# Local attention by whole tiles in plain fp32 on row halves, with the projection of v between the weighted sums

## The chip, the cores and the metric

The kernel runs on one core of a Trainium2 chip. Its time is the device time in microseconds (us) of one launch, as the median of several runs. The engines are named as in the profile: PE is TensorE (PEld its weight loads), DVE is VectorE, ACT is ScalarE, POOL is GpSimd and SP issues the DMAs. Each engine works through its own instructions in order; engines wait for each other on semaphores.

## The reference

Sixteen sequences of 128 rows and 256 columns pass a layer norm, a cross attention with 16 heads, a residual, a second layer norm, and then two equal layers (DEPTH = 2) of a local attention with a gated feed-forward. A sequence is as long as the window, so the local attention is causal attention in one tile of 128 x 128 per head. The change is only in its middle.

```
h = shift_token(x); q, k, v = split(h @ wqkv)          # 8 heads of 64
q, k = rotary_xpos(l2norm(q) * qs, l2norm(k) * ksc)
sim = einsum('bhid,bhjd->bhij', q * 8.0, k)            # where j <= i, else -max
o = softmax(sim) @ v
x = x + o @ wo
h = layer_norm(shift_token(x)) * lg + lb
a, g = split(h @ w1 + b1)
x = x + (a * gelu(g)) @ w2 + b2
```

## The kernel before

The program has three kinds of stage: the cross attention by pairs of sequences, and for each layer an attention over 16 tiles (one sequence each) and a feed-forward over 4 groups of 4 tiles. There is no scheduler: each engine has a function att_step whose body is written out by hand, and that text is the order on that engine. A step i works on four tiles at once: a = i + 2 is projected, b = i + 1 is rotated and transposed, c = i gets its scores and exponentials, d = i - 1 its output projection. The steps are issued by run_steps, most of them in a loop.

Projections are matmuls in fp32r by split_product: both operands are split into a high and a low part and three products are added (L450 to L452). For tile a, PE projects q and k (att_qk, L450 with `hT_hi`), ACT squares them and DVE sums the squares of each head (att_sums, L1250). POOL lays a floor under the sums (L1524), raises them to the power -1/2 (att_rnorm, L1527), adds the two rotary products that DVE made (att_rotate, L1236 and L1239; att_qk_sum, L1534) and scales them (att_qk_scale, L1540). PE transposes q and k of four heads into one PSUM bank (att_transpose_qk, L667).

The scores of a tile are made in two halves h of four heads. ACT copies the transposed q into qm_hi, in which each of two heads has zeros in the other's 64 rows, and k into k_hi (att_qk_hi, L857), and bf16 copies of both (att_qk_bf). DVE makes the low parts qm_lo and k_lo (att_qk_lo, L1080). att_guess (L677, L679) multiplies the bf16 copies and adds the causal mask, DVE takes the largest of each row from it (att_max, L1268, buffer nm), and att_scores adds three fp32r products of all 128 rows and 256 columns and minus that maximum by bf16 matmuls (scores_less_max, L457 to L462). ACT takes the exponential (att_exp, L953), POOL clears what is above the diagonal (att_mask, L1545), ACT and DVE split E into two fp16 parts p1 and p2 (att_p1, L857; att_p2, L1080), and PE forms the weighted sums (att_weighted, L704 to L706). DVE divides them (att_normalise, L1278 and L1281, buffer O), PE transposes O (att_transpose_o, L716), ACT and DVE split it (att_oT), PE multiplies it with wo (att_output, L450 with `OT_hi`), and DVE adds it to y_all (att_residual, L1293).

The next tile's input is transposed by att_transpose_y (L634) and split by att_hT on ACT and DVE. Beside this the feed-forward's weights are split 272 columns a step: high on ACT (weights_high), low on POOL (L1562). Each layer's feed-forward begins with ffn_up, which needs zf_lo of its first group.

Of the kernel before, what the change touches and what calls it, by code (L numbers as in the profile page):

```python
# [7 lines left out]
B, S, D = 16, 128, 256  # L8
P = 128
# [9 lines left out]
PAIRS = B // 2  # L19
# [40 lines left out]
class Signals:  # L60


    def __init__(self, sem):
# [23 lines left out]
        self.qm_zeros_made = sem("qm_zeros_made")  # L87
# [62 lines left out]
        self.qk_hi_ready = sem("qk_hi_ready")  # L150
        self.qk_lo_ready = sem("qk_lo_ready")
# [57 lines left out]
def program(nc, x, ctx, wx, bx, bv, bo, watt, scales, rot, wffn, lng, b1, consts, select, out):  # L209
# [46 lines left out]
    neg_half = sb("neg_half", [P, H * 2])  # L256
    causal = sb("causal", [P, 4, P], bf16)
# [29 lines left out]
    sx("beside_masked", [P, 4608])  # L287
# [29 lines left out]
    sa("set_off", [P, 592])  # L317
# [6 lines left out]
    qm_hi = [[sa(f"qm_hi{i}{h}", [P, 2, 2, P], f32r) for h in range(2)] for i in range(2)]  # L324
    qm_lo = [[sa(f"qm_lo{i}{h}", [P, 2, 2, P], f32r) for h in range(2)] for i in range(2)]
# [121 lines left out]
    def _(pe):  # L447
# [1249 lines left out]
```

## Time and profile before

| what | value |
|---|---|
| median of 3 runs | 816.59 us (814.41 to 818.35) |
| the profiled execution's own time | 818.16 us |
| its span in the trace | 816.4 us |
| PE busy, share of the span | 743.0 us, 91% |
| DVE busy | 607.0 us, 74% |
| ACT busy | 446.3 us, 55% |
| POOL busy | 461.7 us, 57% |
| mean granted TensorE clock | 0.982 |

The trace is of the profiled execution, whose time is 1.6 us above the median. Busy shares are averages over stages that differ: the attention of a layer, its feed-forward and the cross attention each have to be read by themselves. A matmul's row begins when it starts and its duration reaches to the end of its pipeline, so the price of one in a stream is the distance between starts.

### The profile page before, as it was taken

The numbers are of one execution on the slowest core, as the hardware profiler recorded it, in microseconds if no ns is written. First come the engines' busy times: TensorE is split into PE (matmuls) and PEld (weight loads), VectorE is DVE, ScalarE is ACT, GpSimd is POOL, SyncE is SP. The second block draws the span as 40 slices with busy tenths as digits, with TensorE's granted clock in tenths as the row PEclk, the third lists the DMA queues.
The fourth block names the chain that finished last, engine by engine and source line by source line (L and its number), as shares of the span: only waits on it lengthen the run. The fifth ranks groups of instructions, "written<-read, shape, count | busy, mean of one in ns | idle before, by whom it ended". The sixth has DMA issues, their size and how long they took to land. (4 is left out here: it accounts for less than half of the span.)

```text
span 816.4 us, 18474 instructions
## 1 busy us (share of the span) xinstructions
PE 743.0 (91%) x6448; PEld 613.7 (75%) x6448; DVE 607.0 (74%) x1281; ACT 446.3 (55%) x896; POOL 461.7 (57%) x532
## 2 busy tenths in 40 slices
PE   3799999877999999997899998899999998799998
PEld 2678887665877777786688886677778787588887
DVE  4456767557899999998555746899999999566543
ACT  2333443325777777776344533776776776443332
POOL 2323443238898989993034425898898997022030
PEclk9899999999999999999999999999999999999999
DMA  8100000110000000000300020000000000000000
GB/s 302 63 16 16 14 13 0 56 56 1 5 5 6 6 3 6 7 5 7 109 1 0 0 110 1 1 7 5 6 4 5 6 5 7 8 17 13 26 26 26
DMA packets 12592, 19.85 MB, mean 24 GB/s; under 512 B 928, under 2 KB 11648, under 8 KB 11904
## 3 DMA queue, kind: packets, MB, share of 16 engines
q1 hardware_dynamic: 12544, 19.21, 6.8%
q8 instruction: 30, 0.49, 0.3%
q14 instruction: 18, 0.15, 0.1%
HBM read 15.03 MB, written 2.10 MB: 21 GB/s over the span
## 5 line engine op out<-in xcount | busy, mean ns | idle before, releaser
L1527 POOL TENSOR_TENSOR rnorm<-ss,neg_half 128x8 f32<-128x8 f32 x64 | 106.9, 1670 | 6.2 <-POOL ss L1524 1.8
L450 PE MATMUL bank<-att_hi,hT_hi 128*128 128x512 f32 x188 | 82.8, 441 | 6.4 <-DVE hT_lo L1080 6.2
L1534 POOL TENSOR_TENSOR qk<-qk_a,qk_b 128x512 f32<-128x512 f32 x60 | 76.9, 1281 | 0.0
L928 ACT ACTIVATE squares<-bank 128x512 f32<-128x512 f32 x62 | 37.0, 597 | 72.6 <-PE bank L452 71.1
L862 ACT ACTIVATE x_E<-bank_set 128x1024 f32<-128x1024 f32 x32 | 31.0, 1021 | 80.8 <-PE bank_set L537 80.8
L452 PE MATMUL bank<-att_hi,hT_lo 128*128 128x512 f32 x188 | 74.9, 399 | 0.0
L451 PE MATMUL bank<-att_lo,hT_hi 128*128 128x512 f32 x188 | 74.6, 397 | 0.0
L1133 DVE TENSOR_REDUCE x_nm<-bank_set 128x8 bf16<-128x1024 f32 x32 | 37.7, 1219 | 43.4 <-PE bank_set L521 43.4
L1540 POOL TENSOR_TENSOR qk<-qk,rnorm 128x512 f32<-128x512 f32 x64 | 66.7, 1043 | 2.9
L1467 POOL TENSOR_SCALAR rstd<-mv 128x2 f32<-128x2 f32 x16 | 3.1, 192 | 105.2 <-DVE mv L1100 56.9
L1080 DVE TENSOR_TENSOR qm_lo<-bank,qm_hi 64x256 fp32r<-64x256 f32 x128 | 53.6, 419 | 11.3 <-ACT k_hi L857 10.4
L1545 POOL TENSOR_SCALAR_AFFINE_SELECT E<-E 128x512 f32<-128x512 f32 x64 | 41.1, 642 | 25.9 <-ACT E L953 25.9
L857 ACT ACTIVATE p<-E 128x512 f16<-128x512 f32 x64 | 40.3, 630 | 28.1 <-POOL E L1545 28.1
L1577 POOL TENSOR_SCALAR rstd<-mv 128x4 f32<-128x4 f32 x8 | 1.6, 194 | 92.9 <-DVE mv L1360 92.9
L457 PE MATMUL bank_set<-qm_hi,k_hi 128*128 128x256 f32 x128 | 41.7, 326 | 13.0 <-issue 7.7
L1029 ACT ACTIVATE gel<-bank,b_sb 128x512 f32<-128x512 f32 x24 | 16.5, 689 | 65.7 <-PE bank L452 65.7
L1524 POOL TENSOR_SCALAR ss<-ss 128x8 f32<-128x8 f32 x64 | 25.1, 393 | 47.4 <-DVE ss L1250 44.4
L1080 DVE TENSOR_TENSOR p<-E,p 128x512 f16<-128x512 f32 x64 | 51.2, 800 | 0.3 <-ACT p L857 0.3
L1250 DVE TENSOR_REDUCE ss<-squares 128x8 f32<-128x512 f32 x64 | 43.5, 680 | 10.1 <-ACT squares L928 9.9
L450 PEld LDWEIGHTS bank<-att_hi,hT_hi 128*128 128x128 f32 x188 | 36.0, 191 | 19.3 <-DVE hT_lo L1080 9.0
L857 ACT ACTIVATE qm_hi<-bank 64x256 fp32r<-64x256 f32 x128 | 47.5, 371 | 3.5 <-PE bank L667 1.6
L450 PE MATMUL bank_set<-ffn_hi,u_hi 128*128 128x256 f32 x160 | 48.4, 303 | 0.7 <-DVE u_lo L1080 0.7
(174 smaller groups left out, 2627.7 us busy)
## 6 DMA issues: line engine op xcount, KB each, us to landing
stage<-in_wffn SPq DMA_DIRECT2D x2, 2176.0 KB, 8.5
stage<-in_watt SPq DMA_DIRECT2D x2, 2048.0 KB, 10.9
ctx_sb<-in_ctx SPq DMA_DIRECT2D x8, 256.0 KB, 2.7
out<-y_all SPq DMA_DIRECT2D x8, 256.0 KB, 2.1
y_shift<-y_all SPq DMA_DIRECT2D x32, 63.5 KB
x_all<-in_x SPq DMA_DIRECT2D x1, 1792.0 KB, 11.2
wx_sb<-in_wx SPq DMA_DIRECT2D x1, 1024.0 KB, 6.0
select_sb<-in_select SPq DMA_DIRECT2D x1, 384.0 KB, 6.6
```

The lines of the kernel that those rows point to most:

```text
L450: nc.tensor.matmul(out_ap, l_hi, r_hi, start=first, stop=False)
L451: nc.tensor.matmul(out_ap, l_hi, r_lo, start=False, stop=False)
L452: return nc.tensor.matmul(out_ap, l_lo, r_hi, start=False, stop=last)
L457: nc.tensor.matmul(out_ap, k_h, q_h, start=True, stop=False)
L857: return nc.scalar.activation(o, i, ACT.Copy)
L1080: return nc.vector.tensor_tensor(o, a, b, ALU.subtract)
L1133: nc.vector.tensor_reduce(x_nm[q % 2][:, :].rearrange("p (i n) -> p i n", i=2), bank_set[q % 2][:, :, :].rearrange("p i (n t) -> p i n t", ...
L1250: nc.vector.tensor_reduce(ss[:, n, :], squares[:, n, :].rearrange("p (h d) -> p h d", h=H), AX.X, ALU.add).then_inc(g.sums_done, 1)
L1527: nc.gpsimd.tensor_tensor(rnorm[:, n, :], ss[:, n, :], neg_half[:, 0:H], ALU.pow).then_inc(g.rnorm_ready, 1)
L1534: nc.gpsimd.tensor_tensor(qk[a.slot][:, n, :], qk_a[:, n, :], qk_b[:, n, :], ALU.add).then_inc(g.qk_sum, 1)
L1540: nc.gpsimd.tensor_tensor(v, v, broadcast(rnorm[:, n, :].unsqueeze(2), [P, H, HD]), ALU.mult).then_inc(g.qk_ready, 1)
L1545: nc.gpsimd.affine_select(out=E[h][:, :, :], in_=E[h][:, :, :], compare_op=ALU.is_ge, fill=0.0, base=0, pattern=[[0, 4], [1, P]], channel_ ...
```

## The change

- The transposed q and k are kept as plain fp32 in one buffer qkT (two copies of 512 columns on ACT, att_keep_qkT); the high and low parts, their zeros and the memsets of them are gone. One cast of 1024 columns makes the bf16 copy (att_qk_bf).
- att_guess and att_scores work on all eight heads at once. Each head is one matmul on the 64 rows where it lies: even heads on rows 0 to 63 into bank 4, odd heads on rows 64 to 127 into bank 5, in turn. The scores' matmuls are plain fp32. One maximum and one exponential of 1024 columns follow.
- The order on every engine is new. On PE, att_v is taken for tile a, between the two halves of att_weighted of tile c, which now stand in the same step; att_transpose_y works two steps ahead and writes bank 0, which the projection of q uses too.
- The floor under the sums of squares moves from POOL to DVE (att_floor, a maximum over pairs), and so do the low parts of the feed-forward's weights (weights_low).
- ACT's new step: v_hi (b), weights_high, squares of q (a), OT_hi (d), exp (c), qkT half 0 (b), squares of k (a), qkT half 1 (b), p1 half 0 (c), hT_hi (a + 1), p1 half 1 (c), qk_bf (b), y_tile. POOL's: rnorm of q (a), both masks (c), sum and scale of q (a), rnorm, sum and scale of k (a).
- Behind the last step, the first two ffn_up are cut into parts, with the last tile's weighted sums and transposes between them.

```diff
-    k_hi = [[sa(f"k_hi{i}{h}", [P, 2, P], f32r) for h in range(2)] for i in range(2)]
-    k_lo = [[sa(f"k_lo{i}{h}", [P, 2, P], f32r) for h in range(2)] for i in range(2)]
-    qm_bf = sa("qm_bf", [P, 2, 2, P], bf16)
-    k_bf = sa("k_bf", [P, 2, P], bf16)
...
+    qkT = [sa(f"qkT{i}", [P, 2, 2, 2, P]) for i in range(2)]
+    qk_bf = sa("qk_bf", [P, 2, 2, 2, P], bf16)
+    nm = sa("nm", [P, H], bf16)
+    E = sa("E", [P, 2, C4, P])
...
-        return bank[{0: 5, 1: 4}.get(a.c, 7) if a.j is None else 7]
+        return bank[{0: 5, 1: 4}.get(a.c, 0) if a.j is None else 0]
...
-        def att_guess(t, t0, h):
-
-            pe.wait_ge(g.qk_bf_ready, t.times(2, 2 * t0 + h + 1))
-
-            v = bank[4][:, :].rearrange("p (j e t) -> p j e t", j=2, e=2)
-            for j in range(2):
+        def att_guess(c, t0):
+
+            pe.wait_ge(g.qk_bf_ready, c.times(1, t0 + 1))
+            wait(pe, g.exp_done, c.times(1, t0))
+            for i in range(C4):
                 for e in range(2):
-                    nc.tensor.matmul(v[:, j, e, :], qm_bf[:, j, e, :], k_bf[:, j, :], start=(j, e) == (0, 0), stop=False,
-                                     skip_group_check=True)
-            last = nc.tensor.matmul(bank[4][:, :], ident_bf[:, :], causal[:, :, :], start=False, stop=True,
-                                    skip_group_check=True)
+                    rows = slice(HD * e, HD * (e + 1))
+                    nc.tensor.matmul(bank[4 + e][:, i * P:(i + 1) * P], qk_bf[rows, i // 2, 0, i % 2, :],
+                                     qk_bf[rows, i // 2, 1, i % 2, :], start=i == 0, stop=False, skip_group_check=True)
+            for e in range(2):
+                last = nc.tensor.matmul(bank[4 + e], ident_bf[:, :], causal[:, :, :], start=False, stop=True,
+                                        skip_group_check=True)
             last.then_inc(g.guess_ready, 1)
 
-        def att_scores(t, t0, h):
-
-            pe.wait_ge(g.qk_lo_ready, t.times(2, 2 * t0 + h + 1))
-            pe.wait_ge(g.max_ready, t.times(2, 2 * t0 + h + 1))
-            wait(pe, g.exp_done, t.times(2, 2 * t0 + h))
-            v = bank[5][:, :].rearrange("p (j e t) -> p j e t", j=2, e=2)
-            kh, kl, qh, ql = (x[t.slot][h] for x in (k_hi, k_lo, qm_hi, qm_lo))
-            for j in range(2):
-                last = scores_less_max(v[:, j, :, :], kh[:, j, :], kl[:, j, :], qh[:, j, :, :], ql[:, j, :, :],
-                                       nm[t.slot][h][:, 2 * j:2 * j + 2])
+        def att_scores(c, t0):
+
+            pe.wait_ge(g.qkT_kept, c.times(2, 2 * t0 + 2))
+            pe.wait_ge(g.max_ready, c.times(1, t0 + 1))
+            for i in range(C4):
+                for e in range(2):
+                    rows = slice(HD * e, HD * (e + 1))
+                    nc.tensor.matmul(bank[4 + e][:, i * P:(i + 1) * P], qkT[c.slot][rows, i // 2, 1, i % 2, :],
+                                     qkT[c.slot][rows, i // 2, 0, i % 2, :], start=i == 0, stop=False, skip_group_check=True)
+            for i in range(C4):
+                for e in range(2):
+                    less = nm[:, e * C4 + i:e * C4 + i + 1]
+                    last = nc.tensor.matmul(bank[4 + e][:, i * P:(i + 1) * P], broadcast(less, [P, P]), ident_bf[:, :],
+                                            start=False, stop=True, skip_group_check=True)
             last.then_inc(g.scores_ready, 1)
...
-                if on(c):
-                    att_scores(c, t0, 0)
-                if a.within(2, B):
-                    att_transpose_y(a, t0)
-                if on(d):
-                    att_weighted(d, t0, 1)
-                if on(b):
+                if b.j is None and b.c == 0:
                     att_v(b, t0)
                 if on(c):
-                    att_guess(c, t0, 1)
+                    att_guess(c, t0)
                 if on(a):
                     att_qk(a, t0, 0)
                 if on(d):
                     att_transpose_o(d, t0)
-                if i.j is None and i.c == B - 1:
-                    ffn_transpose(t0 // GT)
+                if on(c):
+                    att_scores(c, t0)
+                if on(b):
+                    att_transpose_qk(b, t0, 0)
                 if on(a):
                     att_qk(a, t0, 1)
                 if on(b):
-                    att_transpose_qk(b, t0, 0)
-                if on(c):
-                    att_scores(c, t0, 1)
+                    att_transpose_qk(b, t0, 1)
+                if i.j is None and i.c == B - 1:
+                    ffn_transpose(t0 // GT)
+                if on(d):
+                    att_output(d, t0)
+                if (a + 1).within(2, B):
+                    att_transpose_y(a + 1, t0)
+                if c.within(0, B - 1):
                     att_weighted(c, t0, 0)
-                if on(d):
-                    att_output(d, t0, 0)
-                if on(b):
-                    att_guess(b, t0, 0)
-                    att_transpose_qk(b, t0, 1)
-                if on(d):
-                    att_output(d, t0, 1)
+                if on(a):
+                    att_v(a, t0)
+                if c.within(0, B - 1):
+                    att_weighted(c, t0, 1)
...
-            ffn_up(g0, 0)
+            ffn_up(g0, 0, (0,))
+            att_weighted(final, t0, 0)
+            ffn_up(g0, 0, (1,))
             att_weighted(final, t0, 1)
+            ffn_up(g0, 1, (0,))
             att_transpose_o(final, t0)
-            ffn_up(g0, 1)
-            att_output(final, t0, 0)
-            att_output(final, t0, 1)
+            ffn_up(g0, 1, (1,))
+            att_output(final, t0)
...
-        def att_qk_hi(t, t0, h):
-            act.wait_ge(g.qkT_ready, t.times(2, 2 * t0 + h + 1))
-            wait(act, g.scores_ready, t.times(2, 2 * t0 + h - 3))
-            v = bank[3][:, :].rearrange("p (n j t) -> p n j t", n=2, j=2)
-            for e in range(2):
-                rows = slice(64 * e, 64 * e + 64)
-                copy(qm_hi[t.slot][h][rows, :, e, :], v[rows, 0, :, :])
-            copy(k_hi[t.slot][h][:, :, :], v[:, 1, :, :]).then_inc(g.qk_hi_ready, 1)
-
-        def att_qk_bf(t, t0, h):
-            wait(act, g.guess_ready, t.times(2, 2 * t0 + h))
-            act.wait_ge(g.qk_hi_ready, t.times(2, 2 * t0 + h + 1))
-            copy(qm_bf[:, :, :, :], f(qm_hi[t.slot][h][:, :, :, :]))
-            copy(k_bf[:, :, :], f(k_hi[t.slot][h][:, :, :])).then_inc(g.qk_bf_ready, 1)
...
+        def att_keep_qkT(b, t0, h):
+            act.wait_ge(g.qkT_ready, b.times(2, 2 * t0 + h + 1))
+            wait(act, g.scores_ready, b.times(1, t0 - 1))
+            copy(qkT[b.slot][:, h, :, :, :].rearrange("p n j t -> p (n j t)"), bank[3]).then_inc(g.qkT_kept, 1)
+
+        def att_qk_bf(b, t0):
+            wait(act, g.guess_ready, b.times(1, t0))
+            act.wait_ge(g.qkT_kept, b.times(2, 2 * t0 + 2))
+            copy(qk_bf[:, :, :, :, :], qkT[b.slot][:, :, :, :, :]).then_inc(g.qk_bf_ready, 1)
+
+        def att_exp(c, t0):
+            act.wait_ge(g.scores_ready, c.times(1, t0 + 1))
+            wait(act, g.p2_ready, c.times(2, 2 * t0))
+            nc.scalar.activation(E[:, :, :, :].rearrange("p e c t -> p e (c t)"), bank_set[0][:, :, :], ACT.Exp).then_inc(g.exp_done, 1)
...
+        def att_floor(a, t0, n):
+            wait_apart(dve, g.sums_done, a.times(2, 2 * t0 + n + 1), g.wait_carried)
             wait(dve, g.rnorm_ready, a.times(2, 2 * t0 + n - 1))
-        def att_qk_lo(t, t0, h):
-            dve.wait_ge(g.qk_hi_ready, t.times(2, 2 * t0 + h + 1))
-            v = bank[3][:, :].rearrange("p (n j t) -> p n j t", n=2, j=2)
-            for e in range(2):
-                rows = slice(64 * e, 64 * e + 64)
-                sub(qm_lo[t.slot][h][rows, :, e, :], v[rows, 0, :, :], f(qm_hi[t.slot][h][rows, :, e, :]))
-            sub(k_lo[t.slot][h][:, :, :], v[:, 1, :, :], f(k_hi[t.slot][h][:, :, :])).then_inc(g.qk_lo_ready, 1)
+            nc.vector.tensor_reduce(ss[:, n, :], sums[:, n, :, :], AX.X, ALU.max).then_inc(g.ss_ready, 1)
...
+        def weights_low(c, t0):
+
+            n = WFFN // B
+            cols = bass.ds(c.times(n), n)
+            dve.wait_ge(g.ffn_w_hi, c.times(1, t0 + 1))
+            sub(ffn_lo[:, cols], stage[:, cols], f(ffn_hi[:, cols])).then_inc(g.ffn_w_made, 1)
...
-            nc.gpsimd.tensor_scalar(ss[:, n, :], ss[:, n, :], NORM_FLOOR2, 1.0, ALU.max, ALU.mult).then_inc(g.ss_ready, 1)
-            pool.wait_ge(g.ss_ready, a.times(2, 2 * t0 + n + 1))
```

On PE, the place is the score part of a steady step. Before, for one half of four heads (the second half follows later in the step with the same rows):

```order
L667 MATMUL bank<-const_sb,qk 128x128 x4
L457 MATMUL bank_set<-qm_hi,k_hi 128x256
L459 MATMUL bank_set<-ident_bf,nm 128x128 x2
L461 MATMUL bank_set<-qm_lo,k_hi 128x256
L462 MATMUL bank_set<-qm_hi,k_lo 128x256
...
L704 MATMUL bank_set<-v_hi,p 128x65
```

In the change, from the guess to the transpose of y:

```order
L657 MATMUL bank_set<-qk_bf 128x128 x8
L660 MATMUL bank_set<-causal,ident_bf 128x512 x2
...
L700 MATMUL bank_set<-const_sb,O 128x128 x4
...
L671 MATMUL bank_set<-qkT 128x128 x8
L676 MATMUL bank_set<-ident_bf,nm 128x128 x8
...
L647 MATMUL bank<-const_sb,qk 128x128 x4
L446 MATMUL bank<-att_hi,hT_hi 128x512
...
L446 MATMUL bank_set<-att_hi,OT_hi 128x256
...
L615 MATMUL bank<-const_sb,y_tile 128x128 x2
L691 MATMUL bank_set<-v_hi,p 128x65
```

The eight score matmuls of a tile (L671) stand together behind a single wait for the maximum, and the weighted sums (L691) stand behind the output projection and the transpose of y.

On DVE, the place is the end of a step and the beginning of the next. Before:

```order
L1278 RECIPROCAL rinv<-bank_set 128x4
L1281 TENSOR_TENSOR O<-bank_set,rinv 128x256
L1268 TENSOR_REDUCE nm<-bank_set 128x4
L1080 TENSOR_TENSOR p<-E,p 128x512
...
L1293 TENSOR_TENSOR y_all<-bank_set,y_all 128x256
L1236 TENSOR_TENSOR qk_a<-bank,rot_scaled 128x512
L1239 TENSOR_TENSOR qk_b<-bank,rot_scaled 128x512
L1080 TENSOR_TENSOR qm_lo<-bank,qm_hi 64x2x128 x2
L1080 TENSOR_TENSOR k_lo<-bank,k_hi 128x256
```

In the change:

```order
L1061 TENSOR_TENSOR hT_lo<-bank,hT_hi 128x2x128
L1061 TENSOR_TENSOR p<-E,p 128x512
...
L1280 TENSOR_TENSOR y_all<-bank_set,y_all 128x256
L1258 RECIPROCAL rinv<-bank_set 128x4
L1261 TENSOR_TENSOR O<-bank_set,rinv 128x4x64
L1220 TENSOR_TENSOR qk_a<-bank,rot_scaled 128x512
L1223 TENSOR_TENSOR qk_b<-bank,rot_scaled 128x512
L1258 RECIPROCAL rinv<-bank_set 128x4
L1261 TENSOR_TENSOR O<-bank_set,rinv 128x4x64
L1248 TENSOR_REDUCE nm<-bank_set 128x8
```

The maximum (L1248) now stands behind the rotary products of k and both divisions, and no low parts of q and k are made.

## Rows read from the trace of the kernel before

**Rows 1.** Busy time in one steady step: us, each engine (instructions), clock, DMA.
```profile
591.42:603.75 12.33, 11.84 (x101) 9.74 (x100) 11.72 (x26) 9.18 (x22) 11.24 (x12) 1.00 0.02 5
```

**Rows 2.** Timeline of PE in steady steps: start, duration, engine, line, operation.
```profile
587.21 0.40 PE L677 MATMUL bank_set<-k_bf,qm_bf 128*128 128x128 bf16 x4
...
587.73 0.49 PE L450 MATMUL bank<-att_hi,hT_hi 128*128 128x512 f32 x1
...
589.23 0.60 PE L716 MATMUL bank_set<-const_sb,O 128*128 128x128 f32 x4
589.58 0.48 PE L450 MATMUL bank<-att_hi,hT_hi 128*128 128x512 f32 x1
...
591.42 0.36 PE L457 MATMUL bank_set<-qm_hi,k_hi 128*128 128x256 f32 x1
...
592.59 0.20 PE L704 MATMUL bank_set<-v_hi,p 128*128 128x65 f16 x1
...
603.75 0.36 PE L457 MATMUL bank_set<-qm_hi,k_hi 128*128 128x256 f32 x1
```

**Rows 3.** Timeline of DVE in the same step.
```profile
593.02 0.86 DVE L1080 TENSOR_TENSOR qm_lo<-bank,qm_hi 64x256 fp32r<-64x256 f32 x2 [0.31 <-ACT k_hi L857]
...
594.23 0.68 DVE L1250 TENSOR_REDUCE ss<-squares 128x8 f32<-128x512 f32 x1
594.82 0.17 DVE L1278 RECIPROCAL rinv<-bank_set 128x4 f32<-128x4 f32 x1
...
595.37 0.68 DVE L1268 TENSOR_REDUCE nm<-bank_set 128x4 bf16<-128x512 f32 x1
596.01 0.86 DVE L1080 TENSOR_TENSOR p<-E,p 128x512 f16<-128x512 f32 x1
596.79 0.41 DVE L1293 TENSOR_TENSOR y_all<-bank_set,y_all 128x256 f32 x1
597.13 0.67 DVE L1236 TENSOR_TENSOR qk_a<-bank,rot_scaled 128x512 f32<-128x512 f32 x1
597.73 0.67 DVE L1239 TENSOR_TENSOR qk_b<-bank,rot_scaled 128x512 f32<-128x512 f32 x1
```

**Rows 4.** Groups by line: busy us, mean ns of one, idle before.
```profile
L857 ACT ACTIVATE p<-E 128x512 f16<-128x512 f32 x64 | 40.3, 630 | 28.1 <-POOL E L1545 28.1
...
L862 ACT ACTIVATE x_E<-bank_set 128x1024 f32<-128x1024 f32 x32 | 31.0, 1021 | 80.8 <-PE bank_set L537 80.8
...
L1133 DVE TENSOR_REDUCE x_nm<-bank_set 128x8 bf16<-128x1024 f32 x32 | 37.7, 1219 | 43.4 <-PE bank_set L521 43.4
...
L1524 POOL TENSOR_SCALAR ss<-ss 128x8 f32<-128x8 f32 x64 | 25.1, 393 | 47.4 <-DVE ss L1250 44.4
...
L1562 POOL TENSOR_TENSOR ffn_lo<-stage,ffn_hi 128x272 fp32r<-128x272 f32 x12 | 12.5, 1041 | 0.0
```

**Rows 5.** Chain that ended last: start, us, what.
```profile
583.12 0.61 DVE nm L1268
583.73 0.23 issue
583.96 0.38 PE bank_set L457
```

**Rows 6.** Timeline of PE in the cross attention.
```profile
81.27 1.15 PE L532 MATMUL bank_set<-QM,K 32*128 32x256 f32 x16
82.34 1.07 PE L537 MATMUL bank_set<-ident_bf,x_nm 128*128 128x128 bf16 x16
...
84.35 1.09 PE L567 MATMUL bank<-x_rden,select_sb 128*128 128x128 f32 x8
85.38 0.40 PE L521 MATMUL bank_set<-K_bf,QM_bf 32*128 32x128 bf16 x16
```

**Rows 7.** Timeline of PE at three marks of layer 0: tile 1, tile 14, feed-forward.
```profile
203.99 0.52 PE L457 MATMUL bank_set<-qm_hi,k_hi 128*128 128x256 f32 x1 [1.04 <-issue]
...
365.10 0.36 PE L457 MATMUL bank_set<-qm_hi,k_hi 128*128 128x256 f32 x1 [0.32 <-issue]
...
386.91 0.47 PE L450 MATMUL bank<-zf_hi,ffn_hi 128*128 128x512 f32 x1 [0.50 <-DVE zf_lo L1080]
```

More of the change, by code:

```diff
@@ L626, in att_transpose_y @@
             pe.wait_ge(g.y_tile_ready, a.times(1, t0 + 1))
[L627 to L632 removed]
+            if a.j is not None or a.c >= 2:
+                pe.wait_ge(g.qk_ab_ready, a.times(2, 2 * t0 - 1))
             for c in range(C2):
@@ L695, in att_weighted @@
-        def att_weighted(t, t0, h):
-            if h == 0:
-                pe.wait_ge(g.v_lo_ready, t.times(1, t0 + 1))
-            pe.wait_ge(g.p2_ready, t.times(2, 2 * t0 + h + 1))
-            wait(pe, g.O_ready, t.times(2, 2 * t0 + h))
-            v = bank[6][:, 0:4 * (HD + 1)].rearrange("p (h n) -> p h n", h=4)
-            for i in range(4):
-                vh, vl = v_hi[t.slot][:, 4 * h + i, :], v_lo[t.slot][:, 4 * h + i, :]
-                nc.tensor.matmul(v[:, i, :], p1[h][:, i, :], vh, start=True, stop=False)
-                nc.tensor.matmul(v[:, i, :], p1[h][:, i, :], vl, start=False, stop=False)
-                last = nc.tensor.matmul(v[:, i, :], p2[h][:, i, :], vh, start=False, stop=True)
-            last.then_inc(g.PV_ready, 1)
@@ new lines, in att_weighted @@
+        def att_weighted(d, t0, e):
+            if e == 0:
+                pe.wait_ge(g.v_lo_ready, d.times(1, t0 + 1))
+                if d.j is None and d.c == 0:
+                    wait(pe, g.y_ffn_ready, t0 // B * 2 * GROUPS + FIRST)
+            pe.wait_ge(g.p2_ready, d.times(2, 2 * t0 + e + 1))
+            wait(pe, g.O_ready, d.times(2, 2 * t0 + e))
+            v = bank[6][:, 0:C4 * (HD + 1)].rearrange("p (c n) -> p c n", c=C4)
+            for i in range(C4):
+                vh, vl = v_hi[d.slot][:, 2 * i + e, :], v_lo[d.slot][:, 2 * i + e, :]
+                nc.tensor.matmul(v[:, i, :], p1[e][:, i, :], vh, start=True, stop=False)
+                nc.tensor.matmul(v[:, i, :], p1[e][:, i, :], vl, start=False, stop=False)
+                last = nc.tensor.matmul(v[:, i, :], p2[e][:, i, :], vh, start=False, stop=True)
+            last.then_inc(g.PV_ready, 1)
@@ L715, in att_transpose_o @@
+        def att_transpose_o(d, t0):
+            pe.wait_ge(g.O_ready, d.times(2, 2 * t0 + 2))
+            wait(pe, g.y_att_ready, d.times(1, t0))
             for c in range(C4):
@@ L774, in ffn_ups, with ffn_up @@
                 ffn_up(gr, m)
-        def ffn_up(gr, m):
+        def ffn_up(gr, m, parts=(0, 1)):
             a = 2 + 2 * (m % 2)
@@ L782, in ffn_up @@
                 pe.wait_ge(g.u_ready, gr * (MFULL + 1) + (m - 1))
-            for k in range(2 if m < MFULL else 1):
+            for k in parts if m < MFULL else (0,):
                 for c in range(C2):
@@ L963, in att_oT @@
+        def att_oT(d, t0):
+            act.wait_ge(g.OT_ready, d.times(1, t0 + 1))
+            wait(act, g.att_out_ready, d.times(1, t0))
             copy(OT_hi[:, :, :].rearrange("p c t -> p (c t)"), bank[7][:, :]).then_inc(g.OT_hi_ready, 1)
```

233 lines of the change are left out of this document (98 added, 135 removed).

## The prediction

> **What bounds the kernel now.** I read the busy time of one steady attention step first, because the change touches nothing else. A step takes 12.33 us: PE is busy for 11.84 of it, DVE for 11.72, POOL for 11.24 and ACT for 9.18 [rows 1]. PE ends last, but two engines are within a tenth of it, so work taken from PE alone would gain little. The timeline of PE gives the prices as distances between starts [rows 2]: a projection of six fp32r matmuls 589.23 - 587.73 = 1.50 us, four transposes 589.58 - 589.23 = 0.35, a guess of four heads 587.73 - 587.21 = 0.52, scores of four heads 592.59 - 591.42 = 1.17. From one score group to the same one a step later it is 603.75 - 591.42 = 12.33. The timeline of DVE [rows 3] has the low parts of q and k in 594.23 - 593.02 = 1.21 us for a half, a reduction over 512 columns in 0.59 to 0.64, a division (rinv and O) in 595.37 - 594.82 = 0.55, a p2 in 596.01 to 596.79 = 0.78, the residual in 0.34 and each rotary product in 0.60.
>
> **What the change does to each engine's work in a step.** DVE loses two sets of low parts, 2.4 us [rows 3]. It gains two floors, tiny reductions that I price like the reciprocal, 0.17 plus a short wait, 0.25 each, and 272 columns of weights at about the residual's 0.34: -1.5 in all. POOL loses two operations of 0.39 and one of 1.04 [rows 4], about 1.8. ACT loses four copies of q, two of k and the four bf16 casts, and gains two copies of 512 columns at 0.63, one cast of 1024 columns at the price of an exponential of that width, 1.02 [rows 4], in all roughly -2. PE's projections, transposes, output and weighted sums stay.
>
> PE's scores have no row in the old attention, but the cross attention runs both kinds needed. Its scores in plain fp32 on groups of 32 rows, 16 records, take 82.34 - 81.27 = 1.07 us [rows 6]. One matmul makes two records here, so four groups times 256 columns run together: eight such matmuls one after another would have to hide less. The nearest row for 128 columns is the spreading of the reciprocals, 8 records in 85.38 - 84.35 = 1.03 us, 0.13 each [rows 6]. The new scores are 16 records in eight rounds of two halves; if the halves run beside each other that is 8 x 0.13 = 1.03, and if not 2.06. The eight bf16 subtractions are half of 16 that take 1.07 [rows 6], 0.54. I take 1.03 + 0.54 = 1.57 against 2 x 1.17 = 2.34 before, since four row groups did overlap. The new guess is four rounds, as in the 16 records with 0.40 us [rows 6], and two causal matmuls, about 0.8 against 1.04. PE saves 1.0 us a step, so without any wait a step would be near 10.5.
>
> Switching between row halves and whole tiles has a price too. The entry to the 32-row scores and the way out of them are inside the 1.07 us, about 0.1 each, so four switches a step are in my prices [rows 6]. The Trainium skill ("TensorEngine Tiling (Array Packing)", section Key Properties) says that a change of the tiling mode drains TensorE, and gives no figure. If each switch waited out a pipeline, which the transposes show as 0.60 - 0.35 = 0.25 us [rows 2], a step would be 4 x 0.25 - 0.4 = 0.6 us longer; the rows do not show that much.
>
> **The loop that I expect to set the step.** The engines' orders tie a step into a ring. I follow it from the second division of tile d on DVE, which waits behind the rotary products of k of the step before:
> - DVE: division 0.55 [rows 3] and one maximum of 1024 columns, 1.22 [rows 4]: 1.77.
> - From the maximum's end to PE's first score matmul 583.96 - 583.73 = 0.23 [rows 5].
> - PE in order: scores 1.57, transposes of q and k half 0.35, projection of k 1.50, transposes 0.35, the output projection (twelve matmuls of half a projection's width, 12 x 0.125 = 1.50), two transposes of y 0.2: 5.47.
> - ACT and DVE: the end of PE's pipeline and the handover, about 0.35 (a transpose group's row lasts 0.60, its slot is 0.35 [rows 2], and 0.1 for the semaphore); hT_hi 0.27; p1 of half 1 0.63 [rows 4]; handover 0.05; p2 0.78, residual 0.34, division 0.55, two rotary products 1.20 [rows 3]: 4.17. The next division follows.
>
> The ring is 1.77 + 0.23 + 5.47 + 4.17 = 11.64 us. The exponential, the masks and p1 of half 0 fit inside it: after the scores 0.25 + 1.02 + 0.17 + 0.64, and PE is busy for another 3.9 us. POOL's sum and scale of k begin when the last rotary product is done and take about 2.3 us; PE wants them 4.5 us into the next step, when the ring has put them at about 3.5, so there is a cover of 1 us.
>
> **The sum.** In layer 0 the thirteen steps from tile 1 to tile 14 take 365.10 - 203.99 = 161.1 us, 12.39 each, and from there to the feed-forward 386.91 - 365.10 = 21.8 [rows 7]. Thirteen steps at 11.64 save 13 x 0.75 = 9.8. The last two steps have no tile to project and are pure chain. With the prices above, the first is guess 0.8, maximum 1.4, scores 1.8, exponential 1.3, mask 0.8, two p1 1.3 and the cast 1.1, 8.5; the second goes by scores and exponential (5.3) and then zf, zf_hi, zf_lo for two chunks beside p1 (about 4.4), 9.7. That is 18.2 against 21.8, of which I take 2.8. The first step and the split ffn_up, which fills the wait for O, I put at 1.5 together. A layer saves 9.8 + 2.8 + 1.5 = 14.1, two layers 28.2. From the profiled execution's 818.2 that gives 790.0; the median of the runs stands 1.6 lower, so I forecast 788 us. The memsets that go were on an idle POOL, and the floor's extra wait on DVE lies before the output split: I count both as nothing; if DVE has no slack there, the floors cost up to 0.5 us a step, 14 us.
>
> **The rivals.**
> - **The row halves do not overlap.** The scores then cost 2.06 + 0.54, 1.03 more on the ring, 12.67 a step. Then thirteen steps lose 3.6 a layer where they gained 9.8; with the ends 2 x (-3.6 + 4.3) = 1.4 gained, 815 us. For it: no row of 64 rows exists. Against it: four groups of 32 overlap [rows 6]. Beside this stands the Trainium skill ("TensorE: Matmul & The Clock Gate", section The mechanism): weights load beside a running matmul only where the row group differs, so that only the other half's matmul could hide a load. The 128-row matmuls at 0.13 us a record with all rows in use [rows 6] speak against that rule here; by it the time would also be about 815.
> - **PE is the bound.** If the handovers on ACT and DVE are shorter than I read, PE's own 10.5 us and 0.4 of waits remain: 10.9 a step, 13 x 1.49 x 2 = 39 and the ends 9: 768 us. For it: PE had only 0.5 us idle before [rows 1].
> - **DVE's waits add up.** Floors, weights and a p2 slowed while POOL works add 0.35 to 0.5 us to the ring: 12.05 to 12.15 a step, 797 to 800 us.
> - **Slower: the loads of a half lie bare.** If each round of fp32 waits for its own weights, 0.2 us more than its matmul, the scores cost 8 x 0.2 = 1.6 more, the ring 13.24: 13 x 0.85 x 2 = 22 lost, 8.6 gained at the ends, 818 + 14 = 830 us. It decides for slower from 1.2 us of extra scores on. The 32-row groups of 256 columns show no bare loads, but at 128 columns a load has half as long to hide.
>
> **How the numbers follow.** The ring as laid out has 0.58, with 778 to 800 as its own range (0.3 us of step either way). DVE's waits have 0.12, PE as the bound 0.10, no overlap 0.10, bare loads 0.10. The range takes in no overlap on one side and nearly PE as the bound on the other, 770 to 816, which leaves out some 0.18. A measurement of this kernel tells about 0.5%, 4 us, from no change. Faster is the first three, 0.80, less 0.03 for a ring that I read too short: 0.77. No overlap lands within 0.5% with most of its weight: 0.11. Slower keeps 0.12.
>
> **What would show it.** In the new trace the eight score matmuls should take about 1.0 us with pairs of equal starts, the step 11.3 to 12.0 us, DVE some 10 us busy in it and POOL 9.3; PE should wait once before the scores for the maximum and once before the weighted sums for p2. A score group of 2 us or more, a wait of PE for POOL's scaled q and k, or a step above 12.3 would make the prediction wrong.

## The result, and the profile after

The changed kernel takes 805.0 us (median of four runs, 804.0 to 807.5) against 815.5 us before (median of four, 814.2 to 818.4): a ratio of 0.9858, 95% interval 0.9821 to 0.9894. That is 10.5 us less. The forecast was 788 us, 28 us less: right in its sign, inside its range, and far off in size. The profiled execution took 804.1 us for a span of 802.3, 14.1 less than the span before. At least 2.4 of these 14.1 us are the granted clock's, as the stages below show; the medians differ by 10.5 only.

The view of windows of one steady step, from one score group of PE to the next, answers to [rows 1]. The columns are length, then busy us and instructions of each engine, granted clock and DMA.

```profile
586.34:598.63 12.29, 10.69 (x102) 8.72 (x102) 10.85 (x21) 7.27 (x14) 10.30 (x9) 1.00 0.02 6
```

PE has 1.15 us less to do than before, ACT 1.9, POOL 0.9 and DVE 0.9, yet the step is as long. Ten steps of a layer, taken between the transposes of O, average 12.31 us before and 12.18 after. The timeline of PE in the same step answers to [rows 2] (some rows of a projection left out):

```profile
586.34 1.16 PE L671 MATMUL bank_set<-qkT 64*128 64x128 f32 x16
587.44 0.62 PE L676 MATMUL bank_set<-ident_bf,nm 128*128 128x128 bf16 x8
587.89 0.61 PE L647 MATMUL bank<-const_sb,qk 128*128 128x128 f32 x4
...
592.88 0.19 PE L691 MATMUL bank_set<-v_hi,p 128*128 128x65 f16 x1 [0.91 <-issue]
...
593.24 0.48 PE L446 MATMUL bank<-att_hi,hT_hi 128*128 128x512 f32 x1
...
595.26 0.19 PE L691 MATMUL bank_set<-v_hi,p 128*128 128x65 f16 x1 [0.39 <-DVE O L1261]
...
595.93 0.40 PE L657 MATMUL bank_set<-qk_bf 64*128 64x128 bf16 x8
596.49 0.38 PE L660 MATMUL bank_set<-causal,ident_bf 128*128 128x512 bf16 x1 [0.16 <-issue]
596.52 0.59 PE L446 MATMUL bank<-att_hi,hT_hi 128*128 128x512 f32 x1
...
598.11 0.60 PE L700 MATMUL bank_set<-const_sb,O 128*128 128x128 f32 x4
598.63 1.16 PE L671 MATMUL bank_set<-qkT 64*128 64x128 f32 x16
```

The scores cost what was forecast: 587.44 - 586.34 = 1.10 us for the fp32 part and 0.45 for the subtraction. But PE now stands still twice ahead of the weighted sums: 0.91 us for p2 of half 0, and 0.39 for O of half 0. The timeline of DVE shows what it is doing meanwhile; it answers to [rows 3].

```profile
590.65 0.69 DVE L1233 TENSOR_REDUCE sums<-squares 128x8 f32<-128x512 f32 x1 [0.75 <-ACT squares L911]
591.49 0.17 DVE L1239 TENSOR_REDUCE ss<-sums 128x8 f32<-128x16 f32 x1 [0.15 <-DVE sums L1233]
591.65 1.12 DVE L1061 TENSOR_TENSOR p<-E,p 128x512 f16<-128x512 f32 x1
592.70 0.41 DVE L1061 TENSOR_TENSOR hT_lo<-bank,hT_hi 128x256 fp32r<-128x256 f32 x1
593.03 1.20 DVE L1061 TENSOR_TENSOR p<-E,p 128x512 f16<-128x512 f32 x1
594.15 0.41 DVE L1280 TENSOR_TENSOR y_all<-bank_set,y_all 128x256 f32 x1
594.49 0.17 DVE L1258 RECIPROCAL rinv<-bank_set 128x4 f32<-128x4 f32 x1
594.69 0.42 DVE L1261 TENSOR_TENSOR O<-bank_set,rinv 128x256 f32<-128x256 f32 x1
```

The two p2 took 0.86 and 0.68 us in a step before; now they take 1.12 and 1.20. POOL is at work beside both, and its timeline shows that it is slowed as well (the scale of half 1 alone takes 1.05, the power 1.65):

```profile
590.95 1.28 POOL L1513 TENSOR_TENSOR qk<-qk_a,qk_b 128x512 f32<-128x512 f32 x1
592.31 1.38 POOL L1519 TENSOR_TENSOR qk<-qk,rnorm 128x512 f32<-128x512 f32 x1
593.64 2.10 POOL L1506 TENSOR_TENSOR rnorm<-ss,neg_half 128x8 f32<-128x8 f32 x1
```

Read as distances between starts, the step is one ring: scores 1.55, transposes 0.37, projection of k 1.48, its squares on ACT to the second sum 0.91, sum and floor 1.00, p2 with hT_lo 1.38, p2 1.12, residual and reciprocal 0.54, O and the handover to PE 0.57, weighted sum 0.67, guess 0.59, projection of q 1.59, transposes of O 0.52, together 12.29 us.

**Where the 14.1 us of span went**, in stages that begin and end with the same work in both traces (us, before and after):

| stage | before | after | gained |
|---|---|---|---|
| start to the last cross-attention scores | 160.97 | 158.19 | 2.8 |
| layer 0: to the scores of tile 1 | 43.02 | 44.96 | -1.9 |
| layer 0: thirteen steps | 161.11 | 158.19 | 2.9 |
| layer 0: tile 14 to ffn_up | 21.81 | 17.30 | 4.5 |
| rest of layer 0, to layer 1's entry | 77.62 | 76.77 | 0.9 |
| layer 1: entry to ffn_up | 238.24 | 233.29 | 4.9 |
| rest | 113.6 | 113.6 | 0.0 |

In layer 1 the thirteen steps gain 1.8 (159.79 to 157.99) and the stretch from tile 14 to ffn_up 3.4 (20.69 to 17.29). That layer 0 seems to gain more comes from the trace of before: its first step there took 13.63 us at a granted clock of 0.87, where layer 1's took 12.33 at 1.00, and its stretch behind tile 14 stood at 0.92 against 1.00. These are 1.3 and 1.1 us that nothing here ties to the change.

The first row has nothing to do with attention. The timeline of the kernel before shows why:

```profile
8.57 1.92 POOL L1491 MEMSET qm_hi<- 128x512 f32 x4
8.65 4.17 DVE L1107 TENSOR_SCALAR z_sb<-x_all,mv,rstd 128x256 f32<-128x256 f32 x2 [1.24 <-POOL rstd L1469]
10.44 1.92 POOL L1491 MEMSET qm_lo<- 128x512 f32 x4
```

and that of the kernel after, where the memsets are gone:

```profile
8.51 0.74 DVE L1089 TENSOR_SCALAR z_sb<-x_all,mv,rstd 128x256 f32<-128x256 f32 x2 [1.24 <-POOL rstd L1456]
```

The same two operations take 4.17 us beside the memsets and 0.74 without them; the first of them alone takes 3.85. PE's first transposes start at 9.40 instead of 12.97. By PE's first scores of the cross attention 1.5 us of this are left (22.40 against 23.87). The rest of the 2.8 in the table goes with a longer stretch at the low clock: from 9 to 35 us the mean granted clock was 0.87 before and 0.93 after.

### The profile page after: what moved, and what is told of

It is laid out like the page before. It is cut to its first block, busy times and chain, and to the rows that moved or that the text cites. A ratio compares the mean times of both kernels' runs of the same rounds, so it can differ in the third digit from the quotient of the medians.

```text
span 802.3 us, 18176 instructions
## 1 busy us (share of the span) xinstructions
PE 706.0 (88%) x6544; PEld 580.5 (72%) x6576; DVE 572.9 (71%) x1154; ACT 384.0 (48%) x640; POOL 422.0 (53%) x428
## 4 chain that ended last, share of the span: by engine, by line
PE 68%; DVE 12%; issue 10%; ACT 4%; POOL 2%; DMA 1%; SPq 1%; DVEq 0%; ACTq 0%; POOLq 0%
PE bank L446 7%; PE bank L448 6%; PE bank L447 6%; PE bank_set L446 6%; PE bank_set L448 5%; PE bank_set L447 5%; PE bank_set L671 4%; PE bank L471 3%; DVE p L1061 2%; PE bank_set L517 2%; PE bank_set L676 2%; PE bank L647 2%; PE bank L537 2%; PE bank_set L522 2%; PE bank L490 2%
## 5 line engine op out<-in xcount | busy, mean ns | idle before, releaser
L1506 POOL TENSOR_TENSOR rnorm<-ss,neg_half 128x8 f32<-128x8 f32 x64 | 118.0, 1843 | 64.5 <-DVE ss L1239 64.5
L1519 POOL TENSOR_TENSOR qk<-qk,rnorm 128x512 f32<-128x512 f32 x64 | 76.1, 1189 | 5.7 <-DVE qk L1229 0.9
L1061 DVE TENSOR_TENSOR p<-E,p 128x512 f16<-128x512 f32 x64 | 69.4, 1090 | 6.6 <-ACT p L840 5.4
L691 PEld LDWEIGHTS bank_set<-v_hi,p 128*128 128x128 f16 x256 | 23.7, 98 | 60.3 <-issue 45.6
L1233 DVE TENSOR_REDUCE sums<-squares 128x8 f32<-128x512 f32 x64 | 43.9, 685 | 32.2 <-ACT squares L911 31.1
L691 PE MATMUL bank_set<-v_hi,p 128*128 128x65 f16 x256 | 30.2, 195 | 41.0 <-issue 14.6
L1524 POOL TENSOR_SCALAR_AFFINE_SELECT E<-E 128x512 f32<-128x512 f32 x64 | 45.4, 733 | 16.2 <-ACT E L931 16.2
L446 PE MATMUL bank<-zf_hi,ffn_hi 128*128 128x512 f32 x96 | 40.5, 422 | 10.8 <-DVE zf_lo L1061 5.6
L931 ACT ACTIVATE E<-bank_set 128x1024 f32<-128x1024 f32 x32 | 32.8, 1026 | 32.6 <-PE bank_set L676 32.6
L448 PE MATMUL bank_set<-ffn_hi,u_lo 128*128 128x256 f32 x160 | 45.2, 282 | 0.0
```

What stands on the lines that cost most here:

```text
L446: nc.tensor.matmul(out_ap, l_hi, r_hi, start=first, stop=False)
L448: return nc.tensor.matmul(out_ap, l_lo, r_hi, start=False, stop=last)
L691: nc.tensor.matmul(v[:, i, :], p1[e][:, i, :], vh, start=True, stop=False)
L1061: return nc.vector.tensor_tensor(o, a, b, ALU.subtract)
L1233: nc.vector.tensor_reduce(sums[:, n, :, 0:1].squeeze(2), squares[:, n, :].rearrange("p (h d) -> p h d", h=H), AX.X, ALU.add).then_inc(g.su ...
L1506: nc.gpsimd.tensor_tensor(rnorm[:, n, :], ss[:, n, :], neg_half[:, 0:H], ALU.pow).then_inc(g.rnorm_ready, 1)
```

## The experiments

Theory A: p2 is held up by POOL, both p2 lie on the ring above, and each piece of that ring has its price. Rival B: PE's wait for O of half 0, which I had not counted, sets the step. Rival C: PE or a lucky cover sets it. "Step" is the mean of ten steps of layer 0. A single time is uncertain by some 3 us, since the granted clock varies (the changed kernel's own four runs lie 3.5 us apart, the slower two at 0.978 and 0.980 against 0.984), so the step carries the verdicts. The two ratios are to the kernel before as it ran beside them, at 819.1 and 818.5 us.

| run | step | time |
|---|---|---|
| before | 12.31 | 815.5 |
| changed kernel | 12.18 | 805.0 |
| memsets back | 12.18 | 811.0 |
| narrow sum and scale on POOL | 11.55 | 791.6 |
| own bank for the second weighted sum | 11.86 | 800.6 |
| no floor | 11.84 | 799.8 |
| E in PSUM | 11.99 | 800.6 |
| E in PSUM, early p2, own bank | 11.65 | 788.8 |
| floor on POOL, own bank | 11.66 | 794.9 |
| all of these | 11.66 | 789.2, ratio 0.965 (0.960 to 0.969) |
| halves apart | 12.28 | 811.8 |
| weights on POOL | 11.95 | 802.9 |
| all, p ahead of hT | 10.95 | 772.4, ratio 0.944 (0.941 to 0.947) |

**The memsets put back.**

```diff
+        for i in range(8):
+            nc.gpsimd.memset(spare_fill[:, i, :], 0.0)
         def x_step(p):
```

> The changed kernel with eight memsets of 128x512 fp32 put back on POOL, behind the first power of the layer norm, into a tile that nothing reads. Theory M (they hold up DVE): the two z_sb operations of DVE take about 4.2 us again instead of 0.74, the first transposes of PE start near 13.0 us instead of 9.4, the last scores of the cross attention near 161 us instead of 158.2, and the time is 2 to 3 us longer, about 807. Rival (the start was earlier by other causes, such as where tiles lie or the DMAs): z_sb stays at 0.74 us and nothing moves.

```profile
8.67 4.16 DVE L1090 TENSOR_SCALAR z_sb<-x_all,mv,rstd 128x256 f32<-128x256 f32 x2 [1.24 <-POOL rstd L1457]
8.59 3.78 POOL L1477 MEMSET spare_fill<- 128x512 f32 x8
```

DVE's row and POOL's, from their timelines: 4.16 us again, and the last cross-attention scores at 160.70, 2.5 us later than after the change. That is DVE's wait shown. What it costs PE is less certain, since the eleven traces without memsets differ among themselves, eight of them with a granted clock of 0.87 from 9 to 35 us as here. PE's first scores start between 21.73 and 23.24 us in those eleven and at 23.70 here; the last ones of the cross attention between 158.16 and 159.69. So the memsets cost PE something, and 1.0 to 2.5 us at that mark. Another 4.4 us of this run, against the profiled execution of the changed kernel, have nothing to do with memsets: in its tail of layer 0 the windows show a granted clock of 0.81 for 27.34 us, where the changed kernel had 1.00 for 23.70.

**POOL's sum and scale cut to one head.**

```diff
-            nc.gpsimd.tensor_tensor(qk[a.slot][:, n, :], qk_a[:, n, :], qk_b[:, n, :], ALU.add)
+            m = INNER if a.j is None and a.c < 4 else HD
+            nc.gpsimd.tensor_tensor(qk[a.slot][:, n, 0:m], qk_a[:, n, 0:m], qk_b[:, n, 0:m], ALU.add)
```

> The changed kernel with POOL's sum and scaling of q and k cut to one head of eight (64 of 512 columns) from tile 4 on: what is left out makes q and k stale, nothing else changes. Theory A (both p2 of DVE wait for POOL's operations and lie on the ring): p2 goes from 1.1 to 1.2 us to 0.7 to 0.8, the steady step from 12.25 to 11.5 to 11.7 us, the time to about 788 to 790. Rival B (PE is held by the wait of the second weighted sum for O of the first): most of it also goes, since O stands behind p2 on DVE, but not below 11.9. Rival C (the step is set by PE and the waits are cover): the step stays above 12.1.

The group of both p2 in the view of lines, after the change and here (mean ns is the second number behind the bar):

```profile
L1061 DVE TENSOR_TENSOR p<-E,p 128x512 f16<-128x512 f32 x64 | 69.4, 1090 | 6.6 <-ACT p L840 5.4
```

```profile
L1061 DVE TENSOR_TENSOR p<-E,p 128x512 f16<-128x512 f32 x64 | 46.3, 729 | 8.5 <-ACT p L840 5.4
```

p2 falls to 0.73 us and the step by 0.63 to 11.55. Theory A holds; C is out, and B alone can't give it.

**A bank of its own for the second weighted sum.**

```diff
-            wait(pe, g.O_ready, d.times(2, 2 * t0 + e))
-            v = bank[6][:, 0:C4 * (HD + 1)].rearrange("p (c n) -> p c n", c=C4)
+            if e == 0:
+                wait(pe, g.O_ready, d.times(2, 2 * t0))
+            else:
+                wait(pe, g.y_att_ready, d.times(1, t0))
+            v = bank[6 + e][:, 0:C4 * (HD + 1)].rearrange("p (c n) -> p c n", c=C4)
```

> The changed kernel with the weighted sum of the second half written into bank 7, free since the residual, so that it no longer waits for O of the first half. Theory A (DVE's own work from the second sum to the maximum sets the step): the wait before the second weighted sum falls from 0.4 to 0.1 us or less, but PE waits as much more before the scores, and the step stays within 0.1 us of 12.25; time 802 to 805. Rival B (that wait sets the step): the step falls by 0.3 to 0.5 us to 11.8 to 11.95, time 793 to 797.

The step falls by 0.33. My form of theory A, that DVE alone sets the step, is wrong here: the ring leaves DVE at O and runs through PE's weighted sum and guess. B is right that this wait is on it, and wrong that it is the whole.

**No floor.** The reduction writes ss, the maximum with the floor is left out.

```diff
-            nc.vector.tensor_reduce(ss[:, n, :], sums[:, n, :, :], AX.X, ALU.max).then_inc(g.ss_ready, 1)
```

> The changed kernel without the floor under the sums of squares: the reduction writes ss itself and the tiny maximum is left out (it changes no value unless a sum is below the floor). Theory A (DVE's stretch from the second sum to the maximum sets the step, and one of the two floors stands in it): the step falls by about 0.3 us (0.15 wait and 0.17) to 11.9 to 12.0, the time by 8 us to about 797. Rival C (PE sets the step): the step stays within 0.1 us of 12.25.

It falls by 0.34. The floor's 0.17 and its wait of 0.15 would add up to nearly that, but this is not where it comes from. In the changed kernel p1 of half 1 is done only just before DVE is free for the second p2, at 592.29 + 0.62 = 592.91 against 593.03:

```profile
592.29 0.62 ACT L840 ACTIVATE p<-E 128x512 f16<-128x512 f32 x1
```

Without the floor the second p2 starts right behind p1:

```profile
589.09 0.62 ACT L840 ACTIVATE p<-E 128x512 f16<-128x512 f32 x1
589.74 0.94 DVE L1061 TENSOR_TENSOR p<-E,p 128x512 f16<-128x512 f32 x1
```

In the mean of nine steps the second p2 starts 0.17 us earlier behind the scores, and the other 0.20 is that it waits less for POOL (1.00 us against 1.19). The floors were costed at nothing.

**E in PSUM, so that p2 has one operand in SBUF.**

```diff
-            sub(p2[e][:, :, :], E[:, e, :, :], p1[e][:, :, :]).then_inc(g.p2_ready, 1)
+            sub(p2[e][:, :, :], bank[4 + e][:, :].rearrange("p (c t) -> p c t", c=C4), p1[e][:, :, :])
+                    last = nc.tensor.matmul(bank[4 + e][:, i * P:(i + 1) * P], causal[:, 0, :], ident_bf[:, :], ...)
```

> The changed kernel with E kept in the PSUM banks of the scores: eight causal matmuls of 128 columns join the scores, POOL's masks go, ACT writes E in place, and p1 and p2 read it there, so that p2 has one operand in SBUF instead of two. The order on every engine is otherwise the same. Theory A (p2 waited for POOL because of its two SBUF operands): p2 takes 0.68 to 0.75 us although POOL works beside it, POOL's scale 1.04 to 1.1; the causal matmuls cost PE 0.45 us on the ring, so the steady step is 12.18 - 0.7 + 0.45, about 11.9 us. Rival (any DVE operation beside POOL is slowed): p2 stays at 1.0 us or more and the step comes out at 12.3 or more.

The view of lines has p2 and POOL's scale:

```profile
L1065 DVE TENSOR_TENSOR p<-bank_set,p 128x512 f16<-128x512 f32 x64 | 43.8, 690 | 8.0 <-ACT p L844 5.9
L1523 POOL TENSOR_TENSOR qk<-qk,rnorm 128x512 f32<-128x512 f32 x64 | 66.9, 1045 | 5.7 <-DVE qk L1233 0.9
```

p2 takes 0.69 us and the scale 1.05, where they were 1.09 and 1.19. More than the operands' place changed: POOL has no masks now, and PE has eight matmuls more. But p2 still runs beside POOL, as the timelines show; the whole of this second p2 lies beside POOL's power:

```profile
258.23 0.69 DVE L1065 TENSOR_TENSOR p<-bank_set,p 128x512 f16<-128x512 f32 x1
257.14 1.65 POOL L1510 TENSOR_TENSOR rnorm<-ss,neg_half 128x8 f32<-128x8 f32 x1
```

All p2 between 212 and 330 us take 0.69, and the power that took 2.10 beside a p2 takes 1.65. So p2 and POOL hold each other up when both operands of p2 are in SBUF, and not when one is in PSUM. This is the result that shows the cause. The Trainium skill ("SBUF — State Buffer", section SBUF: two separate sides) states it so: DVE and GpSimd share a port pair as an exclusive lock; a DVE operation with two SBUF inputs contends for it with a GpSimd operation that reads SBUF, one in a two-port mode with any, and whichever comes second waits for the whole of the other. The runs agree with that in direction and about in size: p2 of 591.65 meets a POOL operation that has 0.58 us left and is 0.43 longer than 0.69. That z_sb waited for the memsets would fit the two-port mode of the Trainium skill; no run shows the mode. I had named a p2 slowed by POOL as one of three causes of a rival, and put no number of its own on it.

**The early first p2, with the bank.** p1 and p2 of half 0 go ahead of the squares and sums of k.

> As the kernel with E in PSUM, and p1 and p2 of the first half are done before the second sum of squares (where DVE was idle for 0.75 us), and the second weighted sum has bank 7. The ring from the projection of k through the second sum, the floor, hT_lo, p2, O, guess and scores then loses the first p2 (0.7) and the bank wait (0.33) on top: step 11.9 - 1.0 = 10.9, below PE's own work of 10.7 + 0.45 + 0.2 for the switch, so that PE is the bound at 11.2 to 11.4. Rival: the early p1 holds up the squares on ACT, and the step stays above 11.6.

The step falls to 11.65, not 11.3: another ring took over. Its PE waits 0.27 us for the residual before the second weighted sum.

**Floor on POOL and the bank.** No E in PSUM.

> The changed kernel with the floor back on POOL (as it was before the change) and the second weighted sum in bank 7. If the pieces lie on one ring, their prices add: 12.18 - 0.34 - 0.33 = 11.5 us a step, about 790 us. If another ring or PE is close behind, or POOL's added operations lengthen the p2 that wait for it, less comes: 11.7 or more.

The prices 0.34 and 0.33 give 11.51; 11.66 came. They nearly add: the bank gives its 0.33 in full, the floor less, since p2's mean is still 1004 ns here against 901 in the run without a floor.

**All together.**

> E in PSUM with the early first p2, the second weighted sum in bank 7, and the floor on POOL. PE has 11.1 to 11.3 us of its own work and switches in a step; with the other rings shorter the step should be 11.2 to 11.4 us, the same as without the floor on DVE if PE is the bound there already. Time 780 to 786 us. Rival: POOL (rnorm, sums, scales and floors, about 9.4 us) or ACT's order makes a new wait, step 11.6 or more.

Without the floor on DVE the step is as long as with it, 11.66, so the rival's bound of 11.6 was right and my 11.2 to 11.4 wrong. What holds it is in ACT's timeline:

```profile
567.33 0.59 ACT L847 ACTIVATE qkT<-bank 128x512 f32<-128x512 f32 x1
568.84 0.38 ACT L847 ACTIVATE hT_hi<-bank 128x256 fp32r<-128x256 f32 x1 [0.91 <-PE bank L615]
569.12 0.59 ACT L847 ACTIVATE p<-bank_set 128x512 f16<-128x512 f32 x1
```

p1 of half 1 could run at 567.9, but stands behind hT_hi, which waits 0.91 us for the transposes of y, the last thing behind the output projection. This is the ring that the prediction laid out, with 0.45 us of causal matmuls added to it.

**The score halves apart.**

```diff
-            for i in range(C4):
-                for e in range(2):
+            for e in range(2):
+                for i in range(C4):
```

> The changed kernel with the eight fp32 score matmuls of a step in another order: four on rows 0 to 63, then four on rows 64 to 127, so that neighbours share their rows. If it is the pairing of the two row halves that makes 16 records take 1.10 us, the group now takes about 2.1 us and, since the scores lie on the ring, the step grows from 12.18 to about 13.1 us; time 827 to 832. Rival (neighbours needn't be on different rows; every record costs 0.07 us): the group stays at 1.1 us and the step at 12.18.

The group in PE's timeline takes 594.64 - 593.00 = 1.64 us:

```profile
593.00 1.71 PE L671 MATMUL bank_set<-qkT 64*128 64x128 f32 x16
594.64 0.62 PE L676 MATMUL bank_set<-ident_bf,nm 128*128 128x128 bf16 x8
```

So both expectations missed: neighbours on different rows save 0.54 us, a third, not half. And the step grows by 0.10 only, though the scores are on the ring: later scores shift p2 against POOL, and p2's mean falls from 1090 to 803 ns. Because of these waits the ring's length depends on which operations meet.

**The weights' low parts on POOL.**

> The changed kernel with the low parts of the feed-forward weights (272 columns a step) back on POOL, at the end of its step. Theory (on DVE they lie ahead of its wait for the squares of k, off the ring): the steady step stays within 0.05 us of 12.18. Rival (they cost what they take): the step falls by 0.3 us. If POOL's operation holds up a DVE operation with two SBUF operands or is late itself, it rises by 0.1 to 0.5 us.

The step falls by 0.23, where I expected nothing. DVE still waits for the squares at that place, so its own 0.34 us are off the ring. The lines show another way; masks and p2, here and after the change:

```profile
L1522 POOL TENSOR_SCALAR_AFFINE_SELECT E<-E 128x512 f32<-128x512 f32 x64 | 39.4, 640 | 17.2 <-ACT E L931 17.2
L1061 DVE TENSOR_TENSOR p<-E,p 128x512 f16<-128x512 f32 x64 | 62.0, 973 | 7.5 <-ACT p L840 5.7
```

```profile
L1524 POOL TENSOR_SCALAR_AFFINE_SELECT E<-E 128x512 f32<-128x512 f32 x64 | 45.4, 733 | 16.2 <-ACT E L931 16.2
```

On DVE the subtraction of the weights, two SBUF operands, held up a mask of POOL (733 against 640 ns), so POOL's sum and scale came later and p2 waited longer (1090 against 973). That chain is read from the rows; it was not isolated.

**p1 and p2 of the second half ahead of hT.**

```diff
+                if on(c):
+                    att_p1(c, t0, 1)
                 if (a + 1).within(1, B):
                     att_hT(a + 1, t0)
-                if on(c):
-                    att_p1(c, t0, 1)
```

> The kernel with E in PSUM, early first p2, bank 7 and floor on POOL, and on top p1 and p2 of the second half ahead of hT_hi and hT_lo on ACT and DVE. In the kernel before it hT_hi waits 0.91 us for the transposes of y and holds up p1 of the second half; this is the ring through the output projection that the prediction laid out (11.65 us a step). Without it PE's two waits, 0.27 and 0.19 us, go, and PE's own work of 11.2 us is the step; time 778 to 783. Rival: hT is then late for the next projection or v_hi, and the step stays at 11.6.

The window of one step:

```profile
564.94:575.89 10.95, 10.79 (x114) 9.20 (x113) 9.42 (x19) 7.14 (x14) 8.45 (x8) 1.00 0.02 6
```

PE is busy for 10.79 of 10.95 us and waits for no engine; PE is the bound. That was expected, though at 11.2 us a step and 778 to 783 us: I had put PE's own work too high. 772.4 us (771.0 to 774.6) is 5.6% less than before, and this version beats both kernels.

## Why the prediction was off

- **The work removed: right.** The forecast said 10.5 us of PE (its own terms, 11.84 less 1.0, give 10.8), 10 of DVE and 9.3 of POOL; the window shows 10.69, 10.85 and 10.30. Most of the surplus of the last two is waiting for each other that counts as busy: on DVE 0.43 and 0.51 us of the two p2, on POOL 0.33 of the scale and 0.45 of the power.
- **The score group: right.** 1.10 us against 1.03; the halves overlap, and the rivals "no overlap" and "bare loads" are out. A stop between row halves and whole tiles can be seen once a step, 0.16 us behind the guess.
- **The ring: the failed step.** It names "p2 0.78" once, and was to take 11.64 us. In the step shown, the stretch from the scores to the second p2 took 593.03 - 586.34 = 6.69 us where 6.77 was forecast, and the one from there to the next scores 598.63 - 593.03 = 5.60 where 4.87 was. Of these 0.73, p2 is 1.12 - 0.78 = 0.34, the second division 0.13, and 0.26 is that PE comes later than the maximum: not DVE's rotary products, division and maximum end last, but PE, whose second weighted sum waits for O and is followed by guess, the projection of q and the transposes of O. That wait stood in no step of mine.
- **The first stretch was right in part by luck.** Between the projection of k and the second p2 lies a second way, over squares, sum, floor and the first p2, that I left out. The table takes both from the timelines, as means of nine or ten steps of layer 0 between 212 and 330 us (the steps further up take in a shorter one at the end).

| run | scores to second p2 | second p2 to residual | residual to next scores | sum |
|---|---|---|---|---|
| changed kernel | 6.78 | 1.12 | 4.35 | 12.24 |
| no floor | 6.61 | 0.92 | 4.34 | 11.87 |
| narrow sum and scale on POOL | 6.60 | 0.61 | 4.35 | 11.56 |
| own bank | 6.76 | 1.12 | 4.03 | 11.90 |
| E in PSUM | 7.02 | 0.61 | 4.38 | 12.00 |
| all of these | 7.02 | 0.61 | 4.02 | 11.66 |

p1 of half 1, the end of the way over y, is done 6.57 or 6.58 us behind the scores in the first four of these, so this way alone gives 6.60, and the floor and the slowed first p2 add 0.18 to it. The ring as I drew it, with no wait for POOL and none for O, is 6.60 + 0.61 + 4.02 = 11.23 us by these rows; I had priced it 0.41 too long. Three waits that it lacks are 0.18 at the first p2, 0.51 at the second and 0.33 for O, and 11.23 with these is 12.25, the step that came. That "all of these" takes 11.66, near my 11.64, is luck too: it is 11.23 and 0.45 of causal matmuls. So the ring itself exists, its prices were too high, and what was missing were the waits.
- **Thirteen steps: 9.8 us a layer forecast,** 2.9 came in layer 0, 1.3 of it by the clock, and 1.8 in layer 1. That is 14.9 us less than forecast and the term that was mis-sized. Between the two spans 28.2 us were forecast and 14.1 came; the terms below and the 2.8 of the start nearly cancel.
- **The last two steps: 2.8 forecast, 4.5 came in layer 0, 1.1 of it by the clock, and 3.4 in layer 1,** 17.3 us against the 18.2 laid out. The first step was to gain 1.5 together with the split of ffn_up and lost 1.9 in layer 0, 0.3 in layer 1; the stages behind ffn_up, where the split lies, gained 0.9 and 0.0.
- **"The memsets were on an idle POOL": wrong.** They held DVE for 3.4 us, of which 1.0 to 2.5 came back at the last cross-attention scores; no run tells more closely.
- **The floors "count as nothing": wrong,** 0.34 us of step, inside the bound of 0.5 that was given; some 0.2 of it is the second p2's longer wait for POOL. In cause the rival "DVE's waits add up" was closest: it had this p2, at 12.05 to 12.15 us a step and 797 to 800 us, and was given 0.12.

What stays open: what the waits for POOL cost in a stage with a lower clock, and the 1.9 us that the first step of layer 0 lost, which no run took apart (its mean granted clock was 0.90 before and 0.89 after, while layer 1, at 1.00 in both, lost 0.3).

## What to carry to other kernels

Before an operation is moved or a step shortened, lay DVE's operations with two SBUF operands beside POOL's: where they meet, the price is not the time that it takes alone but that plus what is left of the other's operation, and it changes with phase. Give one operand a place in PSUM, or let them not meet. When a ring is priced, walk every way into each wait, also those that were short before, and price each bank that two halves share.

## What the hardware showed

- 128x512 DVE subtraction with both operands in SBUF: 0.68 us at the least, 1.09 in the mean beside POOL's sum, scale and power, 0.73 with the sum and the scale cut to 64 columns, 0.69 beside POOL with one operand in PSUM.
- Two tensor_scalar of 128x256 on DVE took 4.17 us beside eight memsets of POOL against 0.74 without: the first took 3.85 us and ended about when the memsets did. POOL's later memsets went ahead of a DVE operation that was already waiting.
- fp32 matmuls of 128 columns on alternate row halves: 16 records in 1.10 us; on the same half, one behind the other, 1.64.
- The granted clock fell to 0.5 of 2.4 GHz in the changed kernel behind a stretch in which PE waited 2.8 us for zf_lo; the windows from 684 us on:

```profile
684.00:688.00 4.00, 1.88 (x17) 1.67 (x15) 1.44 (x3) 3.94 (x7) 1.23 (x2) 0.97 0.00 0
688.00:692.00 4.00, 3.30 (x17) 2.42 (x18) 1.49 (x3) 0.35 (x1) 0.00 (x0) 0.50 0.02 5
```

In layer 0 the same stretch kept 1.00, and the run with memsets had 0.81 there: the same code can be granted either.
